# A three-layer relational graph network: 32 tiles of layer one's rows turned from columns on chip, a ScalarE row gather taken out, and the last pair of groups halved

### Which function is being tuned?

```python
def layer(x, src, dst, edge_type, W, W_root, b):
    out = x @ W_root + b
    x_src = x[src]
    for r in range(8):
        mask = (edge_type == r)
        agg = segment_sum(x_src * mask[:, None], dst)
        cnt = segment_sum(mask, dst)
        out = out + (agg / maximum(cnt, 1)[:, None]) @ W[r]
    return out
h = x
for i in range(3):
    h = layer(h, src, dst, edge_type, Ws[i], W_roots[i], bs[i])
    if i < 2: h = relu(h)
return layernorm(x + h)
```

### What was edited?

In layer one ACT's row DMAs are taken out, and ACT and DVE copy columns there as well (of x, which lies in `h_t`): ACT a tile in 8 groups (24 tiles), DVE one in 24 groups (8 tiles, with steps of its own, `TURN_1`, `LAND_1`, `USE_1`). SP takes 13 tiles in layer one, spread up to group 188. Since `ps_w` is in use there, ACT's columns are turned into `ps_r[1]`, and the cell masks are all turned into `ps_r[0]`; PE's look-up now stands ahead of its turn. DVE's columns are turned by PE into the second 128 columns of a `ps_o` bank just ahead of a pair's products, and DVE lands them in the middle of the slot that adds this pair. In all layers the last pair is split: the products of group 206 stand ahead of the sums of group 207, those of group 207 after them, each over 64 columns and in a bank of its own.

```diff
-SYNC_TILES = (14, 13)
-SPACE = 24
-COLUMNS = {"act": (GT - 2, (0, 6)), "dve": (GT - 3, (0, 11))}
+SYNC_TILES = (13, 13)
+COLUMNS = {"act": (GT - 2, (8, 6)), "dve": (GT - 3, (24, 11))}
 TURN, LAND, USE = 2, 4, 8
+TURN_1, LAND_1, USE_1 = 3, 5, 9
...
-        if at[-1] + USE >= NQ - 1:
+        use = at[-1] + (USE_1 if who == "dve" and kind == 0 else USE)
+        if use >= NQ - 1:
             break
-        found.append(((at[-1] + USE) * GT + t, at))
+        found.append((use * GT + t, at))
...
-    at = spread(16, NQ - 14, SYNC_TILES[1]) if kind else [14, 24] + spread(G + 2, NQ - 10, SYNC_TILES[0] - 2)
+    at = spread(16, NQ - 14, SYNC_TILES[1]) if kind else [14, 24] + spread(G + 2, NQ - 20, SYNC_TILES[0] - 2)
-    if kind == 0:
-        owned.update({q * GT + GT - 2: "act_rows" for q in range(G, NQ - 8, SPACE)})
...
+        def out_bank(q):
+            return (q // 2 + (q == NQ - 1)) % 2
+
+        def turned_cols(who, n, kind):
+            bank = {"act": ps_w, "dve": ps_r}[who][n % 2] if kind else ps_r[1]
+            return bank[:, 0:P]
...
# DVE, slot(q)
-                    if q % 2 == 0:
-                        take(dve, o_full[(q - 2) // 2 % 2])
-                        dve.sem_inc(sums_free[(q - 2) // 2 % 2], 1)
+                    if q % 2 == 0 or q - 2 == NQ - 1:
+                        take(dve, o_full[out_bank(q - 2)])
+                        if q - 2 != NQ - 2:
+                            dve.sem_inc(sums_free[(q - 2) // 2 % 2], 1)
...
+                    if look and t == 1:
+                        for n, (tile, at) in enumerate(column_tiles("dve", 0)):
+                            if at[-1] + LAND_1 == q:
+                                nc.vector.tensor_copy(ring[:, tile // GT % G, tile % GT, :],
+                                                      ps_o[out_bank(q - 2)][:, PAIR * WIN:PAIR * WIN + P])\
+                                  .then_inc(dve_cols_in, 1)
...
-                if q >= 2 and q % 2 == 1:
+                if q >= 2 and (q % 2 == 1 or q - 2 == NQ - 2):
                     dve.wait_ge(added, 1)
-                    dve.sem_inc(o_free[(q - 2) // 2 % 2], 1)
+                    dve.sem_inc(o_free[out_bank(q - 2)], 1)
...
# ACT, step q
-                            turned(q - 1 + AHEAD, ps_r[(q - 1 + AHEAD) % 2])
-                        for n, tile in enumerate(tiles):
-                            for k in range(P // LOADS):
-                                if tile // GT - G + 1 + k * 3 // 2 == q:
-                                    gather_rows(x, n, tile, k * LOADS)
-                                    if k + 1 == P // LOADS and n + 2 < len(tiles):
-                                        row_numbers(tiles[n + 2], n % 2)
+                            turned(q - 1 + AHEAD, ps_r[0])
...
# PE
+            def apply_types(u, kind):
                 b = u % 2
                 take(pe, sums_full[b])
                 take(pe, o_free[b])
+                if kind == 0:
+                    for n, (_, at) in enumerate(column_tiles("dve", 0)):
+                        if at[-1] + TURN_1 == 2 * u + 1:
+                            take(pe, cols_ready["dve"])
+                            nc.tensor.transpose(ps_o[b][:, PAIR * WIN:PAIR * WIN + P], dve_cols[:, n % 2, :],
+                                                ident[:, :])
...
+            def apply_types_of_last(q):
+                b, half = q // 2 % 2, slice(q % 2 * GT * WIN, (q % 2 + 1) * GT * WIN)
+                if q % 2 == 0:
+                    take(pe, a_free)
+                    pe.sem_inc(a_free, 1)
+                else:
+                    take(pe, sums_full[b])
+                bank = out_bank(q)
+                take(pe, o_free[bank])
+                for r in range(R):
+                    ins = nc.tensor.matmul(ps_o[bank][:, half], w_rel[:, r, :],
+                                           sums[:, b, r, :, :].rearrange("p t w -> p (t w)")[:, half],
+                                           start=(r == 0), stop=(r == R - 1))
+                ins.then_inc(o_full[bank], 1)
...
                     for q in range(NQ):
+                        if q == NQ - 2:
+                            apply_types_of_last(q)
                         if q + 1 < NQ:
                             sum_edges(q + 1, kind)
-                        if q % 2 == 1:
-                            apply_types(q // 2)
+                        if q == NQ - 1:
+                            apply_types_of_last(q)
+                        elif q % 2 == 1:
+                            apply_types(q // 2, kind)
...
-                        if look and 1 <= q and q - 1 + AHEAD < NQ:
-                            turn(q - 1 + AHEAD, ps_r[(q - 1 + AHEAD) % 2])
                         if look and 2 <= q and q - 2 + AHEAD < NQ:
                             look_up(q - 2 + AHEAD)
+                        if look and 1 <= q and q - 1 + AHEAD < NQ:
+                            turn(q - 1 + AHEAD, ps_r[0])
```

More of the change, by code:

```diff
@@ L268, in rgcn @@
         act_idx_in = pair("act_idx_in")
-        act_rows_in = pair("act_rows_in")
         act_cols_ready = sem("act_cols_ready")
@@ L694, in add_out @@
             def add_out(start, q, t):
-                b, at = q // 2 % 2, (q % 2 * GT + t) * WIN
+                b, at = out_bank(q), (q % 2 * GT + t) * WIN
                 here = out_t[:, bass.ds(start[t], WIN)]
@@ L717, in land_columns @@
                 take(dve, dve_cols_turned)
-                nc.vector.tensor_copy(ring[:, tile // GT % G, tile % GT, :], turned_cols("dve", n))\
+                nc.vector.tensor_copy(ring[:, tile // GT % G, tile % GT, :], turned_cols("dve", n, 1))\
                   .then_inc(dve_cols_in, 1)
@@ L766, in slot @@
                             copy_columns(n, k * LOADS)
-                    if at[-1] + LAND == q:
+                    if not look and at[-1] + LAND == q:
                         land_columns(n, tile)
@@ L923, in _ @@
             idx_of = [act.alloc_register(f"act_idx_done{b}") for b in range(2)]
-            rows_of = [act.alloc_register(f"act_rows_done{b}") for b in range(2)]
-            for reg in idx_of + rows_of:
+            for reg in idx_of:
                 act.reg_mov(reg, 0)
@@ L931, in row_numbers @@
                    .then_inc(act_idx_in[b], 16)
-            def gather_rows(source, n, tile, e):
-                b, q, t = n % 2, tile // GT % G, tile % GT
-                if e == 0:
-                    rows_before, idx_now = act.snap(rows_of[b]), act.snap(idx_of[b])
-                    act.reg_add(rows_of[b], rows_of[b], P * 16)
-                    if n >= 2:
-                        act.wait_ge(act_rows_in[b], rows_before)
-                    act.wait_ge(act_idx_in[b], idx_now)
-                    act.sem_inc(act_step, 1)
-                    take(act, act_step)
-                node = load_value(act, act_row_idx[0:1, b, e:e + LOADS], 0, N - 1,
-                                  "the graph's edges join its nodes")
-                for j in range(LOADS):
-                    act.dma_start(ring[e + j:e + j + 1, q, t, :], source[bass.ds(node[j], 1), :])\
-                       .then_inc(act_rows_in[b], 16)
             def dve_row_numbers(tile, b):
@@ L966, in copy_columns, with land_columns @@
                     ins.then_inc(act_cols_ready, 1)
-            def land_columns(n, tile):
+            def land_columns(n, tile, kind):
                 take(act, act_cols_turned)
-                nc.scalar.copy(ring[:, tile // GT % G, tile % GT, :], turned_cols("act", n)).then_inc(act_cols_in, 1)
+                nc.scalar.copy(ring[:, tile // GT % G, tile % GT, :], turned_cols("act", n, kind)).then_inc(act_cols_in, 1)
             def turned(q, bank):
@@ L998, in layer_sums @@
                 look = kind == 0
-                tiles = [i for i in range(NT) if OWNERS[kind].get(i) == "act_rows"]
                 mine = column_tiles("act", kind)
@@ L1003, in layer_sums @@
                     act.sem_inc(root_added, 1)
-                    for b, tile in enumerate((tiles + [tile for tile, _ in mine])[0:2]):
+                    for b, tile in enumerate([tile for tile, _ in mine[0:2]]):
                         row_numbers(tile, b)
@@ L1029, in layer_sums @@
                             if at[-1] + LAND == q:
-                                land_columns(n, tile)
+                                land_columns(n, tile, kind)
                         for n, (tile, at) in enumerate(dves):
@@ L1033, in layer_sums @@
                                 dve_row_numbers(dves[n + 2][0], n % 2)
-                    if tiles:
-                        rows_now = [act.snap(reg) for reg in rows_of]
-                        for b in range(2):
-                            act.wait_ge(act_rows_in[b], rows_now[b])
                     act.sem_inc(sync_pass_open, 1)
@@ L1229, in _ @@
             rows_of = {who: [pe.alloc_register(f"{who}_needed{b}") for b in range(2)]
-                       for who in ("sync", "act_rows")}
```

(6 more changed lines are left out.)

8 lines of the change are left out of this document (2 added, 6 removed).

### What did one profiled run look like?

How to read it: one execution, slowest core, us unless ns; L and a number is a source line. 1 busy time by engine, 2 the same in 40 slices (tenths; PEclk the granted TensorE clock), 3 DMA queues, 4 the chain that set the end, 5 groups by cost and what they waited for, 6 DMA issues and landing times. The chain is left out here.

```text
span 3105.2 us, 100185 instructions
## 1 busy us (share of the span) xinstructions
PE 2077.3 (67%) x13106; PEld 1917.0 (62%) x13106; DVE 1813.1 (58%) x10398; ACT 1463.8 (47%) x9497; POOL 2234.3 (72%) x2361
## 2 busy tenths in 40 slices
PE   7977777777767666665566666666666666566566
PEld 6856666666666545665565666665565556556566
DVE  5545544445444346666666666664666666666665
ACT  1132222222222156666666666645666666666664
POOL 6647777777777657777777777747777777777772
PEclk9988888889888777777877767787777777777778
DMA  3112222222222132222222222222222222222232
GB/s 105 50 33 56 56 56 56 56 56 56 56 56 56 47 90 56 56 56 56 56 56 56 56 55 56 56 77 62 56 56 56 56 56 55 56 56 56 56 96 64
DMA packets 117512, 182.61 MB, mean 59 GB/s; under 512 B 45039, under 2 KB 76242, under 8 KB 116850
## 3 DMA queue, kind: packets, MB, share of 16 engines
q0 software_dynamic: 75072, 153.90, 19.1%
q1 hardware_dynamic: 39510, 21.71, 2.5%
q10 hardware_dynamic: 2268, 0.59, 0.1%
HBM read 166.42 MB, written 9.60 MB: 57 GB/s over the span
## 5 line engine op out<-in xcount | busy, mean ns | idle before, releaser
L478 POOL DMA_INDIRECT ring<-node_table,src_t x1536 | 1455.5, 948 | 524.5 <-issue 372.6
L1265 PE MATMUL ps_a<-onehot,ring 128*128 128x128 f32 x4992 | 874.1, 330 | 888.8 <-PEq L302 793.1
L1265 PEld LDWEIGHTS ps_a<-onehot,ring 128*128 128x128 f32 x4992 | 760.6, 233 | 953.5 <-issue 858.0
L688 DVE TENSOR_SCALAR onehot<-iota,key,weight 128x128 f32<-128x128 f32 x2496 | 886.7, 369 | 351.5 <-DVEq L302 344.1
L964 ACT COPY act_cols<-h_t 128x1 f32 x8448 | 897.4, 187 | 396.6 <-issue 375.4
L478 POOL DMA_INDIRECT ring<-in_x,src_t x810 | 776.3, 958 | 297.7 <-issue 187.7
L1275 PE MATMUL ps_o<-sums,w_rel 128*128 128x128 f32 x4992 | 925.9, 364 | 61.0 <-PEq L302 60.8
L1275 PEld LDWEIGHTS ps_o<-sums,w_rel 128*128 128x128 f32 x4992 | 904.3, 280 | 69.8 <-issue 69.4
L993 ACT COPY sums<-ps_a 128x512 f32<-128x512 f32 x624 | 365.7, 586 | 912.5 <-ACTq L302 865.3
L712 DVE COPY dve_cols<-h_t 128x1 f32 x4608 | 552.4, 154 | 414.6 <-issue 246.1
L699 DVE TENSOR_TENSOR out_t<-out_t,ps_o 128x16 f32 x2496 | 439.1, 176 | 46.2 <-DVEq L302 28.0
(11 more groups left out here) (148 smaller groups left out, 587.9 us busy)
## 6 DMA issues: line engine op xcount, KB each, us to landing
ring<-node_table SPq DMA_DIRECT2D x3328, 0.5 KB
ring<-in_x SPq DMA_DIRECT2D x1792, 0.5 KB
ring<-node_table,src_t POOLq DMA_INDIRECT x1536
ring<-in_x ACTq DMA_DIRECT2D x1024, 0.5 KB
ring<-in_x,src_t POOLq DMA_INDIRECT x810
node_table<-ring SPq DMA_DIRECT2D x24, 256.0 KB
out_rows<-ring SPq DMA_DIRECT2D x12, 256.0 KB
w_rel<-in_L_gnn_Ws SPq DMA_DIRECT2D x3, 512.0 KB
```

Of the source, the lines that this page charges most:

```text
L478: nc.gpsimd.indirect_dma_start(out=ring[:, q % G, t, :], out_offset=None, in_=source, in_offset=bass.IndirectOffsetOnAxis(ap=src_t[:, q * ...
L688: ins = nc.vector.tensor_scalar(onehot[:, b, t, :], iota_1[:, :], key[:, col:col + 1], weight[:, col:col + 1], ALU.is_equal, ALU.mult)
L1265: ins = nc.tensor.matmul(ps_a[b][:, t * KEYS:(t + 1) * KEYS], ring[:, q % G, t, :], onehot[:, b, t, :], start=True, stop=True)
```

### How long did it take before?

| | us |
|---|---|
| median of 3 runs (lowest, highest) | 3106.48 (3105.36, 3108.71) |
| the profiled execution, its own time | 3107.02 |
| its span, first to last instruction | 3105.2 |
| layer one's loop, POOL's first to last gather | 187.7 to 1077.1 |
| layer two's gathers begin | 1105.9 |
| busy: POOL, PE, DVE, ACT | 2234.3, 2077.3, 1813.1, 1463.8 |
| mean granted PE clock, of 2.4 GHz | 0.802 |

### Did it help?

New time over old: 0.9911, so faster.

3079.82 us, the median of 4 runs (3078.47 to 3082.53), beside 3107.60 of the kernel before (4 runs, 3105.36 to 3110.13): a ratio of 0.9911, 95% interval 0.9894 to 0.9929. Forecast: 3079, range 3073 to 3096.

What follows compares the result with a forecast made beforehand. POOL's gathers were taken to bound layer one, with the consumers' pace the next limit. From 3107.0 us, -26.4 - 1.0 - 0.2 - 0.2 = -27.8 gave 3079.2, the runs' median 0.5 lower: 3079 us, range 3073 to 3096.

Steps and rivals of the forecast that it cites:

- The gathers removed: Layer one's loop: 21 fewer POOL gathers at 1.256 us each save 26.4 us if POOL still ends last.
- The consumers' pace: Layer one: engines consuming gathered tiles take 4.0 to 4.1 us a group, against 4.19 needed for POOL to end last.
- The ratio of 0.85: Layer one before: largest load, ACT's 3.55 us a group, over pace 4.16; used to turn the new 3.5 into a pace.
- The 3.69 us: ACT in layer one before: time from a row-DMA chunk's start to the next evacuation, counted in two groups of three.
- rival 1: Layer one: consumers become the limit at 4.25 us a group, group 207 emptied at 1066.8, total 3091 us; chance 0.14.
- Rival 3: Layer one: DVE's 1024 new copies each hold POOL 154 ns, costing the loop 158 us, total 3237 us; chance 0.02.
- The half products: PE, last pair in all layers: 16 half-width products taken as 1.75 us, between 1.0 and 2.0.
- rival 4: Last pairs: half products do cost half, 1.5 us more gained per later layer, 1 in the first, 3075; chance 0.05.
- The 91 ns: PE weight load of 128 f32 columns: 186 ns less 95 for a bf16 load; 16 can't be under 1.5 us.
- The last pairs of layers two and three: Tails of both later layers: splitting the pair gives +1.75, -0.25 and -1.7 us, -0.2 each.
- -1.7 of adds: Later layers' tails: four of eight last DVE adds removed, 4 x 0.40 and a reload, saving 1.7 us.
- The last pair of layer one: Layer one's tail: splitting the pair changes it by -2.4 to +0.5 us, depending on the clock; -1.0 taken.

Runs made afterwards that it cites:

- the control: The changed kernel itself, unedited, run again on the same chip as the kernel with layer-one-only split and 11 VectorE tiles: 3077.29 us, ratio 0.9907 to the kernel before.
- the fastest kernel: Changed kernel with the last pair split in layer one alone and 11 VectorE column tiles there for 8: 3075.51 us, ratio 0.9896 to the kernel before.

### Why was the prediction right, and where it was not?

**The gathers removed: right in mechanism and size.** 26.4 us were forecast; the last gather starts at 1048.92 for 1049.7 forecast, the last evacuation at 1055.04 for 1054.8. Taking each share back (11.0 us and 28.6 us) and both (717 gathers) shows that POOL's count sets the end as long as the consumers keep up; with 28 ACT tiles they don't.

**The consumers' pace: right in its number, wrong in its working.** 4.0 to 4.1 was forecast, 4.036 measured. ACT's load was right as well: in 300 to 700 us ACT waits 58.3 us for semaphores, which leaves 3.45 us a group for the 3.50 forecast. The ratio of 0.85 between load and pace came out too (3.45 / 4.04), but its working does not hold. The 3.69 us in it run from the cast's end; from the chunk's start, as the text has it, they are 3.36. That makes the load before 3.33, the ratio 0.80 and the forecast 4.4, past the 4.19 allowed: rival 1. And the pace that it was read off had another wait in it. PE's waits of the kernel before, 187 to 819 us, and two of these from its timeline:

```profile
PE ps_a L1265 <- DMA ring<-in_x: 26.1, 8, 4.3
...
488.04 1.31 PE L1265 MATMUL ps_a<-onehot,ring 128*128 128x128 f32 x5 [4.00 <-DMA ring<-in_x]
...
590.71 1.65 PE L1265 MATMUL ps_a<-onehot,ring 128*128 128x128 f32 x6 [3.60 <-DMA ring<-in_x]
```

Six of the eight, 23.7 us together, recur every 103 us, 24.8 groups, and stand at the groups of ACT's row tiles, which were 24 groups apart: those rows came late each time. (The other two are for SyncE's first two tiles, and stay.) Rows 5 carried the sign of it (19.7 us of ACT's idling, ended by "DMA ring<-in_x"), and I passed over it. The change took these waits away, some 0.16 us a group, and by the table the new work put 0.06 in their place (3.94 to 4.00). That these come to the 0.1 that the ratio gave is luck. That ACT's load alone does not set the pace is shown by the kernel without ACT columns; that the largest load over a fixed ratio does not either, by the one without DVE columns. The swapped order of look-up and turn, costed at nothing, was not tried by itself.

**Rival 1 was near.** 28 ACT tiles bring it about: 1063.5 and 3090 us, where rival 1 had 1066.8 and 3091. The room was some 0.15 us a group, as forecast. **Rival 3 is out:** in layer one's loop a gather takes 949 ns on average with 1024 DVE copies beside it, 951 before, 952 in the changed kernel without DVE's columns, and 947 to 952 in every kernel. The Trainium skill ("SBUF — State Buffer", the box on DVE blocking DMA) has a DVE copy in a two-port mode, which it says an f32 copy from SBUF to SBUF brings on, keep GpSimd from writing its descriptors while it runs. Whether these one-column copies run in that mode no run here shows; they did not lengthen the gathers.

**The half products: too cheap in the forecast.** 1.75 was taken, 1.90 to 1.97 measured in the later layers, against 1.95 to 2.02 for whole ones; rival 4 is out. Weight loads by line, the half products in all layers (ns min/median/max), against the earlier trace rows:

```profile
L1278 PEld LDWEIGHTS ps_o<-sums,w_rel x96: 186/192/333, 1051.5 to 3040.2; 128*128 128x128 f32 x96
```

The weights are as wide as before, and 16 of them come 1.9 us long, some 119 ns each. The 91 ns, got by taking a bf16 load for hardly more than start-up, were too low. The rule of the Trainium skill that the prediction weighed ("TensorE: Matmul & The Clock Gate", LDWEIGHTS) gives 107 for one, and as an estimate from it 1.7 for 16: nearer, and still below.

**The last pairs of layers two and three: the wrong step.** -0.2 each was forecast, +0.4 came. The step that failed is "-1.7 of adds": the forecast had the last eight adds wait for the last product, so that four moved ahead of it would be saved. The 0.92 us of idling ahead of them is the handover between two groups of adds on DVE, as long as those at a change of bank in the experiment with the sums of 207 ahead, where the last product was done 2.3 us before its adds; the adds are one chain that starts with group 204, none of the sixteen is removed by the split, and one handover becomes longer. The order on PE left the tail as it was, and four adds left out took 1.46 us off: this is shown. For layer one, where the adds did wait, the step holds.

**The last pair of layer one: right sign, too small.** From POOL's end to the first turn it is 13.11 us before (1077.05 to 1090.16) and 10.85 after: -2.3 where -1.0 was forecast; it is 9.8 in the control and 11.2 in the fastest kernel. The half of 206 fills the wait for the last gather and costs some 0.7 us, and the last product then runs at the higher of the clock's levels, 1.97 us for 3.65. Its low clock in the earlier trace rows I had carried halfway into the forecast. The rows of all kernels go along with PE's work just ahead deciding that: the last product ran at 0.88 to 1.00 where PE had waited 0.2 us or less for the last gather, and at 0.50 to 0.53 where it had waited 0.6 us (kernel before) or 1.5 to 2.1 us (whole pairs, sums of 207 ahead, with and without the four adds, and the fastest kernel). It was not tried by itself.

The sum came out within 1 us since the errors are small and of both signs: 1.2 us too good in the two later layers' tails, 1.3 too bad in layer one's. Their cancelling is luck.

### What carries over to other kernels?

Before a ratio of load to pace is used to forecast another pace, take out of that pace every wait that the change itself removes; they stand in the list of waits by what ended them, and evenly spaced ones name their source by their distance. Where several engines hand each other work, price a new load by taking it away and by adding to it: here a share cost 0.17 alone and 0.10 beside the other, and none of it mattered until the loops crossed the queue that sets the end. Put the granted clock beside every pace: here the two moved together, and the runs do not tell which led. At the end of a stage, follow each engine's own queue backwards before counting work as saved: moving a product ahead saves nothing when the adds behind it were already one unbroken chain.

### What did the runs show of the hardware that was not expected?

- At the higher clock a product with half the moving columns (64 for 128, f32, 128-column weights) is as long as a whole one within 3%: 1.90 and 1.97 us for 16 instructions against 1.95 and 2.02 in the same places. At the lower one too: 3.65 us (fastest kernel) against 3.65 to 3.75.
- DVE's dependent adds stand 0.40 us apart for 0.17 us of work, 0.61 from one group to the next in a bank, and 1.0 to 1.1 where the bank changes.
- SP issues 128 single-row DMAs in 65.7 to 66.5 us in layer one of every kernel here: a limit of 4.23 us a group at 16 groups a tile, just above the pace of the changed kernel (16 x 4.036 = 64.6 us for 67.7 of SP). SP loses 3.1 us of lead a tile there, and after two waits of 1.0 and 2.6 us at its first tiles its lead lasted to the end; a faster pace runs into it, as in the kernel without columns.
